# Moving the gates, the softplus limit and the norm scaling of a state-space stage between VectorE, ScalarE and GpSimd

## The chip, the core and the metric

The kernel runs on one core of a Trainium2 chip. The metric is the device time of one execution in microseconds (us). The engines of the core are TensorE (PE, with its weight loads as PEld), VectorE (DVE), ScalarE (ACT), GpSimd (POOL) and SyncE (SP, which only issues transfers here). Each runs its own instruction list in order; they meet through semaphores.

## The reference, cut to what matters

The whole program is a decoder of two layers over an input x of 4 batches, 512 positions and 256 channels. The change lies in one sublayer, four Mamba layers one after the other. One of them, with L the positions:

```python
u, z = split(x @ in_w)                       # 512 channels each
u = silu(causal_conv(u) + cb)
dt, Bm, Cm = split(u @ xpw)                  # 16, 16, 16
delta = softplus(dt @ dtw + dtb)
h[t] = exp(delta[t] * A) * h[t-1] + delta[t] * u[t] * Bm[t]     # 512 x 16 states
y[t] = sum_n h[t, :, n] * Cm[t, n] + u[t] * D
y = y * silu(z)                              # the gate
x = layer_norm(y @ ow + x) * ln_w + ln_b
```

## The kernel before, in words

`mamba` (from line 1805) works in 16 **turns**, one for each layer and batch (4 x 4). Channels lie on the 128 partitions in four chunks, positions along the free axis. A turn has 16 **units** k = 0 to 15. Units 0 to 7 take the channel chunks 0 and 1 (half 0), units 8 to 15 the chunks 2 and 3 (half 1); each unit takes two of the 16 states. A unit has two parts, a and b, one for each chunk of its half, of 128 x 1024 elements (2 states x 512 positions).

For each part ScalarE makes dA = exp(delta * A) (line 2128, two instructions), VectorE makes bx = delta*u * B into PSUM (line 2257) and scans h = dA * h + bx along the positions (line 2261), GpSimd multiplies h by C in place (line 2014, called hc below), and TensorE adds it into one PSUM bank per chunk with identity products (line 2364, y). Before units 0 and 8 the skip term u * D opens the banks (line 2359, D0 and D1). After unit 7 the banks hold the output of half 0 and after unit 15 that of half 1: `gate` on VectorE (line 2182) reads the two banks, multiplies by silu(z) and writes `yg`. `gate(it, 0)` stands after the scans of unit 8, `gate(it - 1, 1)` after those of unit 0 of the next turn. D1 and D0 wait for these gates, since they overwrite the banks. h has 4 buffers (a scan waits until y of the unit 4 back is added), dA has 2 (an exponential waits for the scan 2 back), and B and C of a unit arrive in 3 buffers of 1 MB: SP loads a unit's (line 1913) when hc of the unit 3 back is done.

Between the units, the same engines prepare the next turn j = it + 1 and finish the turn before; the order is written out by hand, as `if k == ...` in each engine's list. TensorE: input products for u after units 0 and 1, convolution after 2 and 3, projection after 4, rates after 5 and 6, z products after 7 and 9 (`z_part`; the two after 9 wait until ScalarE has taken the first two), the output product `out(it - 1)` after 10 (line 2330; it also waits for the last silu of z). ScalarE: the copies and silus that empty those banks, after units 3 to 6; `softplus1` (after 8 and 9) writes |x| into z and relu(x) into delta; `softplus2` (line 2070, after 9) runs exp(-z), ln(1 + .) and a relu that keeps the part of the logarithm above a limit; `silu_z` after 11 and 12; `softplus3` (line 2079, after 12) makes a polynomial for the small part, from z limited to 2^-8, in a square and an identity with bias (`sq`). VectorE does that limiting in `clip` (line 2178, a minimum over 2048 elements, after unit 9). GpSimd joins the parts: `large_part` after unit 10 (line 1981), `small_part` after 11 (line 1985, waits for `sq`), `rate_sum` after 12 (line 1990, gives delta) and `rate_input` after 13 (line 1994, gives delta*u).

The layer norm of a finished turn: ScalarE copies the output product into x (`residual`, after unit 13), VectorE takes statistics after unit 15, ScalarE a square root (`root`, line 2100, after unit 1), VectorE a reciprocal after unit 2, and GpSimd's `affine` (line 1996, after unit 3) scales four rows of 256 elements by mean and reciprocal (line 2000), then multiplies by the weight and adds the bias (lines 2004 and 2006). Ahead of the first turn the same steps run once without cover, with the joining done by VectorE (`first_rate`, line 2205).

Of the kernel before, what the change touches and what calls it, by code (L numbers as in the profile page):

```python
# [1804 lines left out]
def mamba(nc, g, m):  # L1805
# [9 lines left out]
    with ExitStack() as ctx:  # L1815
# [8 lines left out]
        shift = sb("mb_shift", [P, 4])  # L1824
# [12 lines left out]
        ln = ln_buffers(sb, "mb_ln", TPB)  # L1837
        fln = [ln_buffers(sb, f"mb_fln{i}", 2 * TPB) for i in range(2)]
# [15 lines left out]
        acf = signal("scalar_f", f"xT {each('u')} {each('v')} pr {each('d')} ze ln mx {each('z')}")  # L1854
        acs, act_ = signal("scalar_s", per("dA")), signal("scalar_t", "res lnsqrt")
        dvf, dvs = signal("vector_f", "zs"), signal("vector_s", per("bx", "sc"))
        acq, acd, dvg = signal("scalar_q", "sh sq"), signal("scalar_d", "du0a du0b du1a du1b"), signal("vector_g", "gate0 gate1")
        dvt = signal("vector_t", "lnstats lnmean lnrstd")
        pof, pos, pot = signal("rate", "ll pl dl du"), signal("pool_s", per("hc")), signal("affine", "ln lw lb", B)
# [29 lines left out]
        with nc.Block() as block:  # L1889
# [81 lines left out]
            def _(po):  # L1971
                tt = nc.gpsimd.tensor_tensor
                begin(po, pof, pos, pot)
# [21 lines left out]

                def affine(turn):
                    spread = lambda r: r[:, :].rearrange("p (o n) -> p o n", o=1).broadcast_to([P, TPB, D])
                    po.wait_ge(*dvt.at("lnrstd", turn))
                    for i in range(TPB):
                        s = nc.gpsimd.tensor_scalar(row(turn, i), row(turn, i), ln.mv[:, i, 0:1], ln.rstd[:, i:i + 1], ALU.subtract, ALU.mult)  # L2000
                    s.then_inc(*pot("ln"))
                    po.wait_ge(lw_in, 32 * layer(turn) + 32)
                    po.wait_ge(*pot.at("ln", turn))
# [4 lines left out]
                for it in range(TURNS):  # L2008
                    for k in us:
                        wait_bc(po, k, it)  # L2010
                        for c, part in enumerate("ab"):
                            po.wait_ge(*dvs.at(f"sc{k}{part}", it))
                            hk = h[k % NBUF][:, c, :, :]
                            tt(hk, hk, buffer(k, it)[:, 1, :, :], ALU.mult).then_inc(*pos(f"hc{k}{part}"))  # L2014
                        if it + 1 < TURNS and k == 10:
# [7 lines left out]
                        if it > 1 and k == 3:  # L2023
# [4 lines left out]
            def _(a):  # L2028
                av = nc.scalar.activation
                begin(a, acf, acs, acq, acd, act_, act2)  # L2030
# [20 lines left out]
                def silu_z(j, c):  # L2051
                    a.wait_ge(*(dvg.at("gate1", j - 2) if c >= CU else dvg.at("gate0", j - 1)))
# [1057 lines left out]
```

## Time and profile before

| | us |
|---|---|
| median of 3 runs | 3722.86 (3721.48 to 3722.92) |
| profiled execution | 3724.66 |
| its span, first to last instruction | 3722.9 |
| distance between two gates 0 of neighbouring turns, 2401.95 to 2523.72 | 121.77 |
| VectorE busy, whole span | 2872.0 (77%) |
| ScalarE busy | 1850.2 (50%) |
| GpSimd busy | 1987.2 (53%) |
| TensorE busy | 2960.9 (80%) |

The 16 turns lie between about 1357 and 3320 us of the span; the shares of the whole span mix them with other stages. In the page's slices, VectorE shows a 9 (90% or more busy) from the slice after the start of the turns to their end. A timeline row gives the start, the duration (from the first to the last instruction where several are merged, xN), the engine, the line, the operation with its output and inputs, and in brackets the idle time before it with what ended it.

### The profile page before, as it was taken

How to read it: one execution, taken by the hardware profiler on the slowest of the kernel's cores; microseconds unless marked ns; L12 is line 12 of the kernel's file. 1: busy time of each engine (PE TensorE's matmuls, PEld its weight loads, DVE VectorE, ACT ScalarE, POOL GpSimd, SP SyncE). 2: the span in 40 equal slices, each digit the busy share in tenths (PEclk: the TensorE clock that was granted, in tenths of full speed). 3: DMA queues.
4: the chain of work that ended last, by engine and by line, in shares of the span. 5: the costliest groups of instructions: out<-in, count | busy, mean ns of one | idle time of the engine just before them, and what ended most of it. 6: DMA issues, size and time to landing. Idle time of an engine off the chain costs nothing. (4 is left out here: it accounts for less than half of the span.)

```text
span 3722.9 us, 48371 instructions
## 1 busy us (share of the span) xinstructions
PE 2960.9 (80%) x18386; PEld 1614.7 (43%) x18386; DVE 2872.0 (77%) x3833; ACT 1850.2 (50%) x2899; POOL 1987.2 (53%) x1022
## 2 busy tenths in 40 slices
PE   8968899556599378988898889988898889558733
PEld 3447888433477233434343434334343434234412
DVE  3667676756211349999999999999999999987688
ACT  2433343124111057766776677657775677424334
POOL 0024554212300328788888888798878887842100
PEclk8878887678699689999999999999999999888856
DMA  1000000000333323444434343444444444430000
GB/s 49 0 1 4 4 4 3 7 20 0 124 123 126 77 94 134 156 141 155 150 133 149 129 173 134 148 142 143 155 150 137 143 137 145 138 105 12 2 20 23
DMA packets 120561, 343.54 MB, mean 92 GB/s; under 512 B 14875, under 2 KB 45554, under 8 KB 119570
## 3 DMA queue, kind: packets, MB, share of 16 engines
q1 hardware_dynamic: 114450, 331.91, 26.3%
q0 software_dynamic: 3072, 6.00, 0.8%
q8 instruction: 144, 2.36, 0.3%
q10 hardware_dynamic: 2816, 2.62, 0.2%
q14 instruction: 79, 0.65, 0.1%
HBM read 328.21 MB, written 14.68 MB: 92 GB/s over the span
## 5 line engine op out<-in xcount | busy, mean ns | idle before, releaser
L2014 POOL TENSOR_TENSOR mb_h<-mb_h,mb_BC 128x1024 f32<-128x1024 f32 x512 | 1212.0, 2386 | 407.1 <-DVE mb_h L2261 407.1
L2261 DVE TENSOR_TENSOR_SCAN mb_h<-mb_dA,mb_bx 128x1024 f32<-128x1024 f32 x512 | 1170.5, 2286 | 23.8 <-ACT mb_dA L2128 6.0
L2364 PE MATMUL mb_y<-mb_h,ident 128*128 128x512 f32 x2048 | 998.9, 627 | 216.4 <-POOL mb_h L2014 214.3
L2128 ACT ACTIVATE mb_dA<-mb_delta,mb_A 128x511 f32<-128x511 f32 x1024 | 664.9, 713 | 417.2 <-DVE mb_h L2261 412.1
L2364 PEld LDWEIGHTS mb_y<-mb_h,ident 128*128 128x128 f32 x2048 | 386.8, 198 | 792.1 <-issue 415.9
L2257 DVE TENSOR_TENSOR mb_bx<-mb_du,mb_BC 128x1024 f32<-128x1024 f32 x512 | 630.3, 1231 | 41.4 <-DMA mb_BC<-mamba_BC 4.5
L250 PE MATMUL mb_p<-mb_xT,mb_in_w 128*128 128x512 f32 x512 | 237.3, 607 | 23.2 <-ACT mb_sz L2054 16.7
L250 PE MATMUL mb_p<-mb_upad,mb_convd 128*128 128x512 f32 x512 | 225.0, 592 | 0.8 <-ACT mb_upad L2042 0.8
L1738 DVE TENSOR_TENSOR me_h<-me_s,me_p 128x320 f32<-128x320 f32 x64 | 31.2, 488 | 220.4 <-ACT me_s L1715 220.4
L1692 POOL DMA_INDIRECT me_y<-expert_results,slot x32 | 31.1, 971 | 258.4 <-DMA expert_results<-me_oe 248.9
L250 PEld LDWEIGHTS mb_p<-mb_xT,mb_in_w 128*128 128x128 f32 x512 | 98.8, 195 | 152.3 <-issue 117.9
L250 PEld LDWEIGHTS mb_p<-mb_upad,mb_convd 128*128 128x128 f32 x512 | 96.8, 189 | 124.1 <-issue 124.1
L250 PE MATMUL me_p<-me_xeT,me_W 128*128 128x320 f32 x512 | 141.5, 437 | 0.9 <-ACT me_xeT L1703 0.9
L889 DVE TENSOR_TENSOR rs_X<-rs_p,rs_X 128x128 f32<-128x128 f32 x320 | 89.3, 292 | 57.5 <-PE rs_p L1011 54.7
L753 POOL MEMSET rs_left<- 128x4 f32 x1 | 0.1, 105 | 237.4 <-SPq L736 237.4
L250 PE MATMUL mb_p<-mb_out_w,mb_yg 128*128 128x256 f32 x512 | 121.0, 379 | 0.0
L2128 ACT ACT_TABLE_LOAD x91 | 116.8, 1283 | 1.6
L250 PEld LDWEIGHTS me_p<-me_xeT,me_W 128*128 128x128 f32 x512 | 97.5, 192 | 43.7 <-issue 4.8
L2453 POOL TENSOR_TENSOR fa_A<-fa_E,fa_sm 128x512 f32<-128x512 f32 x32 | 35.7, 1120 | 149.7 <-DVE fa_sm L2580 146.9
L250 PEld LDWEIGHTS mb_p<-mb_out_w,mb_yg 128*128 128x128 f32 x512 | 97.3, 190 | 13.2
L805 ACT ACTIVATE rs_PQ<-rs_p 128x128 f32<-128x128 f32 (+1 forms) x256 | 67.7, 264 | 53.3 <-PE rs_p L1011 46.8
L1234 POOL TENSOR_TENSOR ca_A<-ca_E,ca_sm 128x512 f32<-128x512 f32 x32 | 33.2, 1042 | 106.8 <-DVE ca_sm L1335 102.2
(438 smaller groups left out, 5401.3 us busy)
## 6 DMA issues: line engine op xcount, KB each, us to landing
mb_BC<-mamba_BC SPq DMA_DIRECT2D x256, 1024.0 KB, 5.2
me_W<-in_L_ffn_W SPq DMA_DIRECT2D x24, 1024.0 KB, 9.4
mb_in_w<-in_L_attn_in_proj_w SPq DMA_DIRECT2D x4, 1024.0 KB, 8.1
mb_convd<-in_mamba_taps SPq DMA_DIRECT2D x4, 1024.0 KB, 10.2
expert_rows<-me_zero SPq DMA_DIRECT2D x1, 2560.0 KB, 10.1
x<-in_x SPq DMA_DIRECT2D x4, 512.0 KB, 6.2
me_xe<-expert_rows SPq DMA_DIRECT2D x8, 256.0 KB, 10.5
expert_results<-me_oe ACTq DMA_DIRECT2D x8, 256.0 KB, 7.5
```

The lines of the kernel that those rows point to most:

```text
L250: i = nc.tensor.matmul(out, lhsT, rhs, start=k == 0, stop=k == len(pairs) - 1)
L805: nc.scalar.activation(PQ[h][:, 0:n, :], bank[h][:, 0:2 * n * CH].rearrange("p (x t) -> p x t", x=n), ACT.Copy).then_inc(*act(f"n{h}{k}"))
L889: nc.vector.tensor_tensor(X[h][:, :, :], bank[4 + h][:, 0:P].rearrange("p (x i) -> p x i", x=2), X[h][:, :, :], ALU.add).then_inc(*dve(f"x ...
L1234: nc.gpsimd.tensor_tensor(A[:, u % NE, :, :], E[:, u % NE, :, :], sm[:, u % NE, :].rearrange("p (h o) -> p h o", o=1).broadcast_to([P, HC, ...
L1692: nc.gpsimd.indirect_dma_start(out=y[:, k, i, :], out_offset=None, in_=outs, in_offset=idx(k, i)).then_inc(gathered[i // TPB], 16)
L1738: nc.vector.tensor_tensor(h[:, k, :], s1[:, k % 2, :], bank[3 + 2 * (k % 2)][:, 0:CAP], ALU.mult).then_inc(*dve(f"h{k}"))
L2014: tt(hk, hk, buffer(k, it)[:, 1, :, :], ALU.mult).then_inc(*pos(f"hc{k}{part}"))
L2128: i = av(dA[k % 2][:, c, s, 1:], delta[:, it % 2, mc, 1:], ACT.Exp, scale=A[:, MC * layer(it) + mc, n:n + 1])
L2257: tt(full(bx), du[c][:, :].rearrange("p (o t) -> p o t", o=1).broadcast_to([P, SU, T]), buffer(k, it)[:, 0, :, :], ALU.mult).then_inc(*dvs ...
L2261: nc.vector.tensor_tensor_scan(flat(h[k % NBUF][:, c, :, :]), flat(dA[k % 2][:, c, :, :]), flat(full(bx)), 0.0, ALU.mult, ALU.add).then_in ...
L2364: i = mm(ybank[c][:, :], m.ident[:, :], h[k % NBUF][:, c, s, :], start=False, stop=e == HALF - 1 and s == SU - 1)
L2453: nc.gpsimd.tensor_tensor(A[:, u % NE, :, :], E[:, u % NE, :, :], sm[:, u % NE, :].rearrange("p (h o) -> p h o", o=1).broadcast_to([P, HC, ...
```

## The change

The minimum of `clip` on VectorE goes. ScalarE makes the same value as exp of minus (relu(z + ln 2^-8) - ln 2^-8), in a relu and a second exponential over 2048 elements (`small_exponential`, after unit 11); the first exponential now writes into `lnv`, and the logarithm and its relu (`large_log`) move from after unit 9 to after unit 10. The gates leave VectorE: ScalarE copies the two banks into `yg` (`copy_y`, after unit 9 for half 0, after unit 1 of the next turn for half 1) and GpSimd multiplies `yg` by silu(z) in place (after units 9 and 1). D1 and D0 wait for the copies in place of the gates. The scaling of the norm moves from GpSimd to ScalarE (`normalise`, after unit 4), with a small instruction on VectorE for -mean * reciprocal, and the rest of `affine` moves from after unit 3 to after unit 5. The last turn's gate 1 stays on VectorE (`last_gate`).

```diff
@@ tiles and signals
-        shift = sb("mb_shift", [P, 4])
+        shift = sb("mb_shift", [P, 5])
+        shifted = sb("mb_shifted", [P, TPB])
@@ GpSimd
+                def gate(it, half):
+                    po.wait_ge(*acy.at(f"y{half}", it))
+                    po.wait_ge(*acf.at("z3", it))
+                    y, s = (yg1[:, :, :], sz1[:, it % 2, :, :]) if half else (yg0[:, it % 2, :, :], sz0[:, :, :])
+                    tt(y, y, s, ALU.mult).then_inc(*pog(f"gate{half}"))
                 def affine(turn):
...
-                    po.wait_ge(*dvt.at("lnrstd", turn))
-                    for i in range(TPB):
-                        s = nc.gpsimd.tensor_scalar(row(turn, i), row(turn, i), ln.mv[:, i, 0:1], ln.rstd[:, i:i + 1], ALU.subtract, ALU.mult)
-                    s.then_inc(*pot("ln"))
                     po.wait_ge(lw_in, 32 * layer(turn) + 32)
-                    po.wait_ge(*pot.at("ln", turn))
+                    po.wait_ge(*act_.at("ln", turn))
...
+                        if it and k == 1:
+                            gate(it - 1, 1)
+                        if k == 9:
+                            gate(it, 0)
                         if it + 1 < TURNS and k == 10:
                             large_part(it + 1)
...
-                        if it > 1 and k == 3:
+                        if it > 1 and k == 5:
                             affine(it - 2)
@@ ScalarE
                 def silu_z(j, c):
-                    a.wait_ge(*(dvg.at("gate1", j - 2) if c >= CU else dvg.at("gate0", j - 1)))
+                    a.wait_ge(*(pog.at("gate1", j - 2) if c >= CU else pog.at("gate0", j - 1)))
...
                 def softplus2(j):
                     a.wait_ge(*acf.at("d3", j))
-                    av(z, z, ACT.Exp, scale=-1.0).then_inc(*acf("ze"))
+                    a.wait_ge(*pof.at("dl", j - 1))
+                    av(full(lnv), z, ACT.Exp, scale=-1.0).then_inc(*acf("ze"))
+
+                def large_log(j):
                     a.wait_ge(*acf.at("ze", j))
-                    a.wait_ge(*pof.at("dl", j - 1))
-                    av(full(lnv), z, ACT.Ln, bias=1.0).then_inc(*acf("ln"))
+                    av(full(lnv), full(lnv), ACT.Ln, bias=1.0).then_inc(*acf("ln"))
                     a.wait_ge(*acf.at("ln", j))
                     av(full(lnv), full(lnv), ACT.Relu, bias=shift[:, 0:1]).then_inc(*acf("mx"))
 
+                def small_exponential(j):
+                    a.wait_ge(*acf.at("ze", j))
+                    av(z, z, ACT.Relu, bias=shift[:, 4:5]).then_inc(*acf("zr"))
+                    a.wait_ge(*acf.at("zr", j))
+                    av(z, z, ACT.Exp, scale=-1.0, bias=shift[:, 4:5]).then_inc(*acf("zs"))
+
                 def softplus3(j):
-                    a.wait_ge(*dvf.at("zs", j))
+                    a.wait_ge(*acf.at("zs", j))
...
+                def copy_y(it, half):
+                    a.wait_ge(*pps.at(f"y{HALF * half + HALF - 1}", it))
+                    a.wait_ge(*ppt.at("out", it - 2))
+                    for c in range(CU):
+                        i = av(yg(it, half * CU + c), ybank[c][:, :], ACT.Copy)
+                    i.then_inc(*acy(f"y{half}"))
...
+                def normalise(turn):
+                    a.wait_ge(*dvt.at("lnshift", turn))
+                    for i in range(TPB):
+                        s = av(row(turn, i), row(turn, i), ACT.Identity, bias=shifted[:, i:i + 1], scale=ln.rstd[:, i:i + 1])
+                    s.then_inc(*act_("ln"))
...
                 softplus2(0)
+                large_log(0)
+                small_exponential(0)
                 softplus3(0)
...
+                        if it > 1 and k == 4:
+                            normalise(it - 2)
                         if more and k in (3, 4):
                             copy_u(j, 2 * k - 6)
...
                             softplus1(j, (2, 3))
+                        if k == 9:
+                            copy_y(it, 0)
+                        if more and k == 9:
                             softplus2(j)
+                        if more and k == 10:
+                            large_log(j)
+                        if more and k == 11:
+                            small_exponential(j)
                         if more and k in (11, 12):
                             silu_z(j, 2 * k - 22)
...
                         if it > 1 and k == 1:
                             root(it - 2)
+                        if it and k == 1:
+                            copy_y(it - 1, 1)
@@ VectorE
+                nc.vector.memset(shift[:, 4:5], float(np.log(SMALL)))
...
-                def clip(j):
-                    v.wait_ge(*acf.at("ln", j))
-                    tsc(z, z, SMALL, None, ALU.min).then_inc(*dvf("zs"))
-
-                def gate(it, half):
-                    v.wait_ge(*pps.at(f"y{HALF * half + HALF - 1}", it))
-                    v.wait_ge(*ppt.at("out", it - 2))
-                    v.wait_ge(*acf.at("z3", it))
+                def last_gate():
...
                     for c in range(CU):
-                        i = tt(yg(it, half * CU + c), ybank[c][:, :], sz(it, half * CU + c), ALU.mult)
-                    i.then_inc(*dvg(f"gate{half}"))
+                        i = tt(yg(turn, CU + c), ybank[c][:, :], sz(turn, CU + c), ALU.mult)
+                    i.then_inc(*pog("gate1"))
...
                     nc.vector.reciprocal(ln.rstd[:, :], ln.sd[:, :]).then_inc(*dvt("lnrstd"))
+                    v.wait_ge(*dvt.at("lnrstd", turn))
+                    stt(shifted[:, :], ln.mv[:, :, 0], -1.0, ln.rstd[:, :], ALU.mult, ALU.mult).then_inc(*dvt("lnshift"))
...
-                        if it and k == 0:
-                            gate(it - 1, 1)
-                        if k == HALF:
-                            gate(it, 0)
-                        if more and k == 9:
-                            clip(j)
@@ TensorE
                 def out(turn, free):
-                    t.wait_ge(*dvg.at("gate1", turn))
+                    t.wait_ge(*pog.at("gate1", turn))
...
                         if e == 0:
-                            t.wait_ge(*(dvg.at("gate0", it) if half else dvg.at("gate1", it - 1)))
+                            t.wait_ge(*(acy.at("y0", it) if half else acy.at("y1", it - 1)))

```

## Rows read from the trace of the kernel before

**Rows 1.** One turn by stretches: us, busy (instructions) of PE, PEld, DVE, ACT, POOL; PEclk, DMA, GB/s.

```profile
2401.95:2523.72 121.77, 108.60 (x265) 48.37 (x264) 117.66 (x79) 83.14 (x112) 102.35 (x43) 0.97 0.44 145
```

**Rows 2.** Timeline of VectorE, units 8 to 10 of a turn: start us, us, engine, line, operation.

```profile
2401.95 1.29 DVE L2187 TENSOR_TENSOR mb_yg<-mb_y,mb_sz 128x512 f32<-128x512 f32 x2 [0.64 <-PE mb_y L2364]
2403.16 1.22 DVE L2257 TENSOR_TENSOR mb_bx<-mb_du,mb_BC 128x1024 f32<-128x1024 f32 x1
...
2408.01 2.29 DVE L2261 TENSOR_TENSOR_SCAN mb_h<-mb_dA,mb_bx 128x1024 f32<-128x1024 f32 x1
2410.21 1.20 DVE L2180 TENSOR_SCALAR mb_upad<-mb_upad 128x2048 f32<-128x2048 f32 x1
2411.33 1.22 DVE L2257 TENSOR_TENSOR mb_bx<-mb_du,mb_BC 128x1024 f32<-128x1024 f32 x1
```

**Rows 3.** Timeline of VectorE, first unit of the next turn, and the next gate 0.

```profile
2463.68 1.29 DVE L2187 TENSOR_TENSOR mb_yg<-mb_y,mb_sz 128x512 f32<-128x512 f32 x2
2464.89 1.22 DVE L2257 TENSOR_TENSOR mb_bx<-mb_du,mb_BC 128x1024 f32<-128x1024 f32 x1
...
2523.72 1.29 DVE L2187 TENSOR_TENSOR mb_yg<-mb_y,mb_sz 128x512 f32<-128x512 f32 x2 [0.33 <-PE mb_y L2364]
```

**Rows 4.** Timeline of TensorE around units 9, 0, 3 and 4.

```profile
2415.51 3.60 PE L250 MATMUL mb_p<-mb_xT,mb_in_w 128*128 128x512 f32 x8
...
2461.66 1.98 PE L2364 MATMUL mb_y<-mb_h,ident 128*128 128x512 f32 x4 [0.34 <-POOL mb_h L2014]
2465.03 1.98 PE L2359 MATMUL mb_y<-mb_u,mb_diagD 128*128 128x512 f32 x4 [1.38 <-DVE mb_yg L2187]
...
2484.02 7.03 PE L250 MATMUL mb_p<-mb_upad,mb_convd 128*128 128x512 f32 x16
...
2503.42 1.98 PE L2364 MATMUL mb_y<-mb_h,ident 128*128 128x512 f32 x4 [0.33 <-POOL mb_h L2014]
```

**Rows 5.** Timeline of ScalarE, units 9 to 13 of the same turn.

```profile
2399.92 1.91 ACT L2072 ACTIVATE mb_upad<-mb_upad 128x2048 f32<-128x2048 f32 x1
...
2405.09 2.00 ACT L2077 ACTIVATE mb_lnv<-mb_lnv,mb_shift 128x2048 f32<-128x2048 f32 x1
...
2417.12 2.71 ACT L2128 ACTIVATE mb_dA<-mb_delta,mb_A 128x511 f32<-128x511 f32 x4
...
2424.16 2.00 ACT L2084 ACTIVATE mb_poly<-mb_poly,mb_shift 128x2048 f32<-128x2048 f32 x1
...
2427.47 2.56 ACT L2128 ACTIVATE mb_dA<-mb_delta,mb_A 128x511 f32<-128x511 f32 x4
```

**Rows 6.** Timeline of ScalarE, the root and unit 4 of the next turn.

```profile
2458.26 0.30 ACT L2102 ACTIVATE mb_ln_sd<-mb_ln_mv,mb_shift 128x4 f32<-128x4 f32 x1
...
2480.57 1.06 ACT L2042 ACTIVATE mb_upad<-mb_p 128x512 f32<-128x512 f32 x2
```

**Rows 7.** Timeline of GpSimd, units 9 to 15 and 0.

```profile
2410.37 3.26 POOL L2014 TENSOR_TENSOR mb_h<-mb_h,mb_BC 128x1024 f32<-128x1024 f32 x1 [1.17 <-DVE mb_h L2261]
...
2429.99 4.18 POOL L1985 TENSOR_TENSOR mb_poly<-mb_poly,mb_upad 128x2048 f32<-128x2048 f32 x1
...
2452.32 13.91 POOL L2014 TENSOR_TENSOR mb_h<-mb_h,mb_BC 128x1024 f32<-128x1024 f32 x6
```

**Rows 8.** Timeline of VectorE, first scans of units 12 and 13.

```profile
2427.14 2.29 DVE L2261 TENSOR_TENSOR_SCAN mb_h<-mb_dA,mb_bx 128x1024 f32<-128x1024 f32 x1
...
2434.41 2.29 DVE L2261 TENSOR_TENSOR_SCAN mb_h<-mb_dA,mb_bx 128x1024 f32<-128x1024 f32 x1
```

**Rows 9.** Groups by line, 1428 to 3255 us (15 turns): busy, mean ns | idle before, releaser.

```profile
L2014 POOL TENSOR_TENSOR mb_h<-mb_h,mb_BC 128x1024 f32<-128x1024 f32 x481 | 1139.0, 2388 | 294.0 <-DVE mb_h L2261 294.0
...
L2128 ACT ACT_TABLE_LOAD x87 | 111.6, 1283 | 1.5
```

**Rows 10.** Timeline of VectorE ahead of the first turn.

```profile
1348.82 2.29 DVE L2209 TENSOR_TENSOR mb_poly<-mb_poly,mb_upad 128x2048 f32<-128x2048 f32 x1 [1.64 <-ACT mb_poly L2084]
```

**Rows 11.** The page's part 6: count, KB each, median us from issue to landing.

```profile
mb_BC<-mamba_BC SPq DMA_DIRECT2D x256, 1024.0 KB, 5.2
```

More of the change, by code:

```diff
@@ L1853, in mamba @@
         pps = signal("tensor_s", "D0 " + " ".join(f"y{k}" for k in us[:HALF]) + " D1 " + " ".join(f"y{k}" for k in us[HALF:]))
[L1854 to L1859, printed above, removed]
+        acf = signal("scalar_f", f"xT {each('u')} {each('v')} pr {each('d')} ze ln mx zr zs {each('z')}")
+        acs, act_ = signal("scalar_s", per("dA")), signal("scalar_t", "res lnsqrt ln")
+        dvs = signal("vector_s", per("bx", "sc"))
+        acq, acd, acy, pog = signal("scalar_q", "sh sq"), signal("scalar_d", "du0a du0b du1a du1b"), signal("scalar_y", "y0 y1"), signal("gate", "gate0 gate1")
+        dvt = signal("vector_t", "lnstats lnmean lnrstd lnshift")
+        pof, pos, pot = signal("rate", "ll pl dl du"), signal("pool_s", per("hc")), signal("affine", "lw lb", B)
         dve2, act2 = Steps(sem("mb_vector2"), "res " + LN_VECTOR), Steps(sem("mb_scalar2"), LN_SCALAR)
@@ L1972, in _ @@
                 tt = nc.gpsimd.tensor_tensor
-                begin(po, pof, pos, pot)
+                begin(po, pof, pos, pot, pog)
                 nc.gpsimd.memset(upad[:, :, 0:DCONV - 1], 0.0).then_inc(padded, 1)
@@ L2029, in _ @@
                 av = nc.scalar.activation
-                begin(a, acf, acs, acq, acd, act_, act2)
+                begin(a, acf, acs, acq, acd, acy, act_, act2)
                 def copy_x(j):
@@ L2159, in _ @@
                 root(TURNS - 2)
+                normalise(TURNS - 2)
                 ln_scalar(nc, a, dve2, act2, 0, fln[0])
@@ L2168, in _ @@
                 flat = lambda t: t.rearrange("p s t -> p (s t)")
-                begin(v, dvf, dvs, dvg, dvt, dve2)
+                begin(v, dvs, dvt, dve2)
                 v.wait_ge(prepared, 2)
@@ L2174, in _ @@
                 nc.vector.memset(shift[:, 3:4], 13.0 / 16.0)
+                nc.vector.memset(shift[:, 4:5], float(np.log(SMALL)))
                 tsc(full(A), full(A), -1.0, None, ALU.mult).then_inc(prepared, 1)
                 v.wait_ge(prepared, 3)
-                def clip(j):
-                    v.wait_ge(*acf.at("ln", j))
-                    tsc(z, z, SMALL, None, ALU.min).then_inc(*dvf("zs"))
-                def gate(it, half):
-                    v.wait_ge(*pps.at(f"y{HALF * half + HALF - 1}", it))
-                    v.wait_ge(*ppt.at("out", it - 2))
-                    v.wait_ge(*acf.at("z3", it))
+                def last_gate():
+                    turn = TURNS - 1
+                    v.wait_ge(*pps.at(f"y{UN - 1}", turn))
+                    v.wait_ge(*ppt.at("out", turn - 2))
+                    v.wait_ge(*acf.at("z3", turn))
+                    v.wait_ge(*pog.at("gate0", turn))
                     for c in range(CU):
-                        i = tt(yg(it, half * CU + c), ybank[c][:, :], sz(it, half * CU + c), ALU.mult)
-                    i.then_inc(*dvg(f"gate{half}"))
+                        i = tt(yg(turn, CU + c), ybank[c][:, :], sz(turn, CU + c), ALU.mult)
+                    i.then_inc(*pog("gate1"))
                 def statistics(turn):
                     v.wait_ge(*act_.at("res", turn))
-                    v.wait_ge(*pot.at("ln", turn - 1))
+                    v.wait_ge(*act_.at("ln", turn - 1))
                     for i in range(TPB):
@@ L2222, in last_affine @@
                         s = tsc(row(turn, i), row(turn, i), ln.mv[:, i, 0:1], ln.rstd[:, i:i + 1], ALU.subtract, ALU.mult)
-                    s.then_inc(*pot("ln"))
+                    s.then_inc(*act_("ln"))
                     v.wait_ge(lw_in, 32 * layer(turn) + 32)
-                    v.wait_ge(*pot.at("ln", turn))
+                    v.wait_ge(*act_.at("ln", turn))
                     tt(tiles(turn), tiles(turn), spread(lnw), ALU.mult).then_inc(*pot("lw"))
@@ L2240, in last_norm @@
                     ln_vector(nc, v, m, dve2, act2, i, fln[i], x, x)
-                clip(0)
                 first_rate()
@@ L2274, in _ @@
                 add_input(0)
-                gate(TURNS - 1, 1)
+                last_gate()
                 last_norm(0)
```

## The prediction

> **What bounds the kernel now.** I read the slices of the page first: VectorE is the only engine that stays at 90% or more through all the turns. One turn on its own says the same [rows 1]: of 121.77 us, VectorE is busy for 117.66, TensorE for 108.60, GpSimd for 102.35, ScalarE for 83.14. So VectorE sets the pace, but two others have only 13 and 19 us to spare, and a share of a turn does not tell where in the turn the spare time lies. That is read from the timelines: ScalarE is filled without a gap from unit 9 to unit 12 (2399.92 to 2426.16) [rows 5], GpSimd from `small_part` after unit 11 to unit 0 of the next turn (2429.99 to 2466.23) [rows 7], TensorE nearly so from D0 to the end of half 0 (the only wait I found there is 0.33 us) [rows 4]. These three full stretches follow one another in time. That is the point on which my forecast turns.
>
> **What VectorE is spared.** Taken as the time by which the next instruction starts late, not as busy time. Gate 0: 0.64 idle, then 1.21 from its start to the next start, less 0.13 that usually stands there: 1.7 us [rows 2]. Gate 1: 1.21 less about 0.1, so 1.1 us [rows 3]. Clip: the scan before it ends at 2410.30 and the next product starts at 2411.33 where 0.1 is usual: 0.9 us, though its row says 1.20, since it starts under the scan's end [rows 2]. The added instruction for -mean * reciprocal has four elements; it cannot be a gain, and as the nearest row, the ScalarE root of four elements, takes 0.30, I put it at 0.25 (0 to 0.5) [rows 6]. Together 3.45 us a turn. If VectorE went on setting the pace, turns would take 118.3 us.
>
> **What ScalarE is given.** In `small_exponential` a relu and an exponential over 2048 elements: 2.00 and 1.91 [rows 5]. In `copy_y` two copies from PSUM to SBUF, twice a turn: 1.06 each time [rows 6]. `normalise`: four rows of 256 elements, between the 0.30 of a four-element instruction and half of the 2.71 that four of 511 take, so 1.2 to 2.7; I take 1.7 by length [rows 5, 6]. This one lies at unit 4 ahead of `copy_u`, whose copies end at 2481.63 and are wanted by the convolution at 2484.02 [rows 4, 6]: 2.4 us of cover. The low end and my value cost nothing, the high end 0.3 us a turn. Table loads, 1.283 us each, stay as many as they are, since each exp, ln and silu keeps a neighbour of another kind [rows 9].
>
> The trace gives the clip as 1.20 us on VectorE and the two instructions in its place as 3.91 on ScalarE [rows 2, 5]. The Trainium skill, in ScalarE: Activation LUTs, section "Rules for kernel authors", says to put min, max, add and mul on VectorE and not on ScalarE. By the busiest engine alone the move would gain 0.9 us a turn; by that rule it should be undone, and the trace agrees on the durations.
>
> **What GpSimd is given.** Two gates of 1024 elements at the price of hc, 2.39 on average [rows 9]; below that nothing is seen, and 3.26 is the most, beside the clip, which goes [rows 7]. Four scalings leave it (four instructions, about the same 4.8 us). Its total stays; no transfer moves, but each load of B and C waits for an hc, so whatever makes GpSimd late makes a load late by as much. A load lands 5.2 us after issue [rows 11].
>
> **The new waits, and what they close.** `copy_y` for half 0 waits for y of unit 7, in front of `softplus2`. Before, ScalarE began that exponential at 2399.92, though the half's output was there only at about 2401.9, when gate 0 started [rows 2, 5]. Now queued behind that wait are the exponential, dA of unit 10, logarithm and all up to `sq`. `small_part` waits for `sq`, and hc 12 to 15 are queued behind it. y of unit 15 needs hc 15, `copy_y` for half 1 needs that y, D0 needs the copy, and TensorE's work from D0 leads to y of unit 7. So there is a closed loop over TensorE, ScalarE and GpSimd in which no VectorE instruction stands. Its length:
> - D0 to the output of half 0: 2465.03 to 2523.72, less the 0.33 wait, 58.4 [rows 3, 4];
> - ScalarE from there to `sq`: the old chain 2399.92 to 2426.16 is 26.2, plus copies 1.06, relu 2.00, exponential 1.91: 31.2 [rows 5, 6];
> - GpSimd from `small_part` to the end of hc 15, back to back: 2429.99 to 2461.6 (four of the six hc merged in the last row), 31.6 [rows 7];
> - the last products of y: 2.0 [rows 4]; the copies 1.1 [rows 6].
>
> Sum 124.3 us a turn. Before, the loop was open at ScalarE: VectorE's gate, and not ScalarE, waited for y. A turn cannot be shorter than the loop, so it grows from 121.77 to 124.3, by 2.5 us, whatever VectorE saves.
>
> VectorE will show the loop as waits for dA. All ScalarE work up to dA of unit 12 shifts by the later start (2.03 from 2399.92 to 2401.95), the copies and 3.91: 7.0 us. dA 12a, ready before at about 2418.5 (half of its row), is ready at about 2425.5; its scan stood at 2427.14 and would stand at 2424.5 with gate 0 and clip gone: 1.0 us of waiting. dA 13a is ready at 2435.8 in place of 2428.8; its scan at 2434.41 would stand at 2432.8: 3.0 us [rows 5, 8]. The z products after unit 9, which started at 2415.51 as soon as the first silus allowed, also start 7 us later [rows 4], but y 10, queued behind them, has until unit 14.
>
> **Sum.** 15 turns have the loop: 15 * 2.5 = 38. The last turn prepares nothing and only loses gate 0: -1.7. Ahead of the first turn relu, exponential and one table load for it stand in line, while VectorE waits there for ScalarE [rows 10]: 2.00 + 1.91 + 1.28 = +5.2. The tail keeps gate 1 and its chain: 0. In all +41.5. The profiled execution took 3724.66, 0.05% over the median of 3722.86; its span is 3722.9. From the median: **3764 us**.
>
> **Rivals.**
> 1. *Faster.* VectorE stays the bound because ScalarE's burst fits: 15 * -3.45 - 1.7 + 5.2 = -48, 3675 us. For it: ScalarE is busy for only 83 of 122 us. It needs the loop to be 6 us shorter than my sum, and each of its pieces is read from a full stretch. Chance 0.11.
> 2. *Only late exponentials.* The loop has slack that I don't see (y of unit 7 earlier), and VectorE alone pays 4.0 of waiting for 3.45 saved: +0.55 * 15 - 1.7 + 5.2 = +12, 3735 us; between 3722 and 3748 with the unknown ends. Chance 0.17, of it 0.07 within 0.2%.
> 3. *One table load fewer.* After the logarithm another load stands before the next exponential: 87 loads on line 2128 in 15 turns are nearly 6 a turn, and none is missing at that place [rows 9]. If one went, the loop would be 1.28 shorter: 3745 us. Chance 0.03. The Trainium skill, ScalarE: Activation LUTs, section "Table sets: the hidden batching unit", says that ln and then exp need one load, as one set holds both; the trace disagrees.
> 4. *Much slower.* GpSimd, 3 us later than before at `small_part` (`sq` at 2433.2, where it started at 2429.99) [rows 7], makes the loads for units 0 to 2 late on top, with 5.2 us each to landing [rows 11]. It decides once a load is issued less than that before VectorE wants it; at 1 us for each of three loads, 45 us more: 3809 us. Chance 0.07.
>
> The forecast keeps 0.62, between 3745 and 3790: the loop at 124.3 may be off by 1 us to either side (the 0.33, the length of `normalise`, the signal times that I left out). The range 3722 to 3790 holds the forecast, rival 2 and rival 3, 0.82. About 0.2%, 7.4 us, can be told from no change here: faster 0.11, same 0.07, slower 0.82.
>
> **What would show it.** Gate 0 to gate 0 no longer exists on VectorE, so the turn is read from D1 to D1: 124 to 125 us if the loop holds, 118 for rival 1. VectorE should show waits for dA of some 15 us for unit 12 and 45 for unit 13 in all, GpSimd a wait of about 6 us a turn in `small_part` for ScalarE, ScalarE waits for y in both `copy_y`. If VectorE shows no idle time, or ScalarE does not wait for TensorE at `copy_y`, the forecast fails.

## The result and the profile after

| | before | after |
|---|---|---|
| median of 6 runs each, us | 3722.17 (3715.36 to 3731.17) | 3764.52 (3757.28 to 3772.63) |
| profiled execution, its span | 3724.66, 3722.9 | 3757.28, 3755.5 |
| one turn, D1 to D1, mean of the first 14 | 121.79 | 124.35 |

The changed kernel takes 1.0114 times as long [1.0097, 1.0131]: 42 us more, and 3764 was forecast. The profiled execution is the shortest of its six. In its trace the stretch ahead of the turns ends 8.4 us earlier than in the trace of before (the last ScalarE instruction of `softplus1` for turn 0 ends at 1327.93 in place of 1336.37), in code that the diff leaves alone. So I compare the turns and their start, not the spans.

First the page's head and its part 1 (engine, busy us, share, instructions).

```profile
span 3755.5 us, 48462 instructions
...
PE 2962.7 (79%) x18383; PEld 1634.2 (44%) x18386; DVE 2847.9 (76%) x3772; ACT 1965.9 (52%) x3053; POOL 1971.8 (53%) x993
```

VectorE is busy for 24 us less than before (2872.0), ScalarE for 116 more (1850.2), GpSimd for 15 less (1987.2). The work has moved as the diff says, and the kernel is slower. The answer must lie in the idle time, so next come the costliest groups, part 5 of the page; behind the last bar stands the idle time just before them and what ended most of it.

```profile
L2303 DVE TENSOR_TENSOR_SCAN mb_h<-mb_dA,mb_bx 128x1024 f32<-128x1024 f32 x512 | 1170.4, 2286 | 80.5 <-ACT mb_dA L2158 63.8
...
L250 PE MATMUL mb_p<-mb_xT,mb_in_w 128*128 128x512 f32 x512 | 272.0, 681 | 153.8 <-ACT mb_sz L2061 147.4
...
L1986 POOL TENSOR_TENSOR mb_poly<-mb_poly,mb_upad 128x2048 f32<-128x2048 f32 x15 | 62.5, 4168 | 83.8 <-ACT mb_poly L2099 83.8
```

The scans now wait for dA. TensorE's z products wait for ScalarE's silus, and `small_part` on GpSimd (line 1986) waits for the root of ScalarE's chain, where before it ran without a gap [rows 7]. The view of waits, over the turns, counts them (us in total, times, longest):

```profile
PE mb_p L250 <- ACT mb_sz L2061: 117.2, 14, 8.4
...
ACT mb_yg L2112 <- PE mb_y L2400: 113.6, 30, 6.7
...
POOL mb_poly L1986 <- ACT mb_poly L2099: 83.8, 15, 7.5
...
DVE mb_h L2303 <- ACT mb_dA L2158: 58.6, 29, 3.7
...
PE mb_y L2395 <- ACT mb_yg L2112: 18.8, 16, 1.2
...
DVE mb_bx L2299 <- DMA mb_BC<-mamba_BC: 8.3, 15, 1.1
```

ScalarE waits 30 times for y at its copies (line 2112), twice a turn; GpSimd 15 times, once a turn, for 5.6 us on average; VectorE 29 times for dA, 58.6 us in all. These are the places that the forecast named. The loads of B and C add 8.3 us in all.

Now one turn, engine by engine, as the forecast cut it. ScalarE's timeline (start, us, engine, line, operation; in brackets the idle time before and its releaser):

```profile
2418.44 1.09 ACT L2112 ACTIVATE mb_yg<-mb_y 128x512 f32<-128x512 f32 x2 [1.96 <-PE mb_y L2400]
...
2447.41 2.00 ACT L2099 ACTIVATE mb_poly<-mb_poly,mb_shift 128x2048 f32<-128x2048 f32 x1
...
2483.20 1.08 ACT L2112 ACTIVATE mb_yg<-mb_y 128x512 f32<-128x512 f32 x2 [5.12 <-PE mb_y L2400]
...
2498.78 2.07 ACT L2129 ACTIVATE x<-x,mb_shifted,mb_ln_rstd 128x256 f32<-128x256 f32 x4 [1.12 <-DVE mb_shifted L2246]
...
2542.41 1.09 ACT L2112 ACTIVATE mb_yg<-mb_y 128x512 f32<-128x512 f32 x2 [2.07 <-PE mb_y L2400]
```

GpSimd's timeline of the same turn:

```profile
2449.49 4.17 POOL L1986 TENSOR_TENSOR mb_poly<-mb_poly,mb_upad 128x2048 f32<-128x2048 f32 x1 [4.97 <-ACT mb_poly L2099]
...
2471.83 16.24 POOL L2017 TENSOR_TENSOR mb_h<-mb_h,mb_BC 128x1024 f32<-128x1024 f32 x7
...
2496.37 2.35 POOL L2017 TENSOR_TENSOR mb_h<-mb_h,mb_BC 128x1024 f32<-128x1024 f32 x1 [0.29 <-DVE mb_h L2303]
```

And TensorE's:

```profile
2481.18 1.99 PE L2400 MATMUL mb_y<-mb_h,ident 128*128 128x512 f32 x4 [0.32 <-POOL mb_h L2017]
2484.33 1.98 PE L2395 MATMUL mb_y<-mb_u,mb_diagD 128*128 128x512 f32 x4 [1.17 <-ACT mb_yg L2112]
...
2538.67 3.70 PE L2400 MATMUL mb_y<-mb_h,ident 128*128 128x512 f32 x8
```

The reader can walk round the loop once. From the copies of y 7 (2418.44) to the end of `sq` (2449.41) ScalarE takes 31.0. GpSimd starts 0.08 later; four of the seven hc merged in its second row end at 2471.83 + 4/7 * 16.24 = 2481.1, 31.6 after its start. The products of y 15 take 2.0, the copies 1.1, and from D0 (2484.33) to the end of y 7 (2538.67 + 3.70 = 2542.37) TensorE takes 58.0. The next copies of y 7 start at 2542.41, 123.97 after the first. At every step the next engine starts within 0.1 us of the end of the one before. That the stretches themselves are full, the busy times by window show (start and end, length, then busy us and instructions of PE, PEld, DVE, ACT, POOL, the granted clock, DMA share, GB/s):

```profile
2484.33:2542.37 58.04, 58.04 (x133) 24.29 (x134) 56.21 (x33) 39.94 (x60) 43.61 (x20) 1.00 0.50 166
2418.44:2449.41 30.97, 22.61 (x54) 10.57 (x53) 29.38 (x17) 30.72 (x30) 23.19 (x9) 0.89 0.39 136
2449.49:2481.11 31.62, 25.74 (x75) 13.49 (x73) 27.84 (x23) 18.55 (x29) 31.62 (x12) 0.95 0.28 99
```

In the first TensorE is busy for all of 58.04 us, in the second ScalarE for 30.72 of 30.97, in the third GpSimd for all of 31.62. VectorE has idle time in each of the three. TensorE's granted clock in its own stretch is 1.00, so a lower clock is not what makes that stretch long.

The mean turn, 124.35, is 0.4 us longer than this one. TensorE's stretch takes 58.03 us in each of the first 14 turns; the 0.4 arises in two other places. In six of them ScalarE waits 0.10 to 0.61 us for a z product in the middle of its stretch, which then takes 31.2 to 31.7. In two (125.23 and 125.21) the products of y 14 and 15 follow 3.92 us of idle time on TensorE, the granted clock is 0.50 (the 1.2 GHz level) for 3.4 us of them, and y 15 ends 1.3 us later. One of these two, in TensorE's timeline and by window:

```profile
1977.62 8.92 PE L2400 MATMUL mb_y<-mb_h,ident 128*128 128x512 f32 x16 [3.92 <-POOL mb_h L2017]
...
1977.80:1981.21 3.41, 3.41 (x5) 1.35 (x6) 3.33 (x2) 3.38 (x6) 3.41 (x2) 0.50 0.06 22
```

### The profile page after: what moved, and what is told of

Read it like the earlier page. It is cut to its first block and busy times, and to the rows that moved or that the text cites. A ratio compares the mean times of both kernels' runs of the same rounds, so it can differ in the third digit from the quotient of the medians.

```text
span 3755.5 us, 48462 instructions
## 1 busy us (share of the span) xinstructions
PE 2962.7 (79%) x18383; PEld 1634.2 (44%) x18386; DVE 2847.9 (76%) x3772; ACT 1965.9 (52%) x3053; POOL 1971.8 (53%) x993
## 5 line engine op out<-in xcount | busy, mean ns | idle before, releaser
L2017 POOL TENSOR_TENSOR mb_h<-mb_h,mb_BC 128x1024 f32<-128x1024 f32 x512 | 1199.9, 2359 | 376.2 <-DVE mb_h L2303 376.1
L2400 PE MATMUL mb_y<-mb_h,ident 128*128 128x512 f32 x2048 | 969.3, 618 | 128.4 <-POOL mb_h L2017 127.9
L2158 ACT ACTIVATE mb_dA<-mb_delta,mb_A 128x511 f32<-128x511 f32 x1024 | 656.5, 712 | 133.2 <-DVE mb_h L2303 121.1
L250 PE MATMUL mb_p<-mb_xT,mb_in_w 128*128 128x512 f32 x512 | 272.0, 681 | 153.8 <-ACT mb_sz L2061 147.4
L250 PEld LDWEIGHTS mb_p<-mb_xT,mb_in_w 128*128 128x128 f32 x512 | 111.2, 221 | 307.0 <-ACT mb_sz L2061 160.7
L1738 DVE TENSOR_TENSOR me_h<-me_s,me_p 128x320 f32<-128x320 f32 x64 | 31.2, 487 | 220.3 <-ACT me_s L1715 220.3
L1986 POOL TENSOR_TENSOR mb_poly<-mb_poly,mb_upad 128x2048 f32<-128x2048 f32 x15 | 62.5, 4168 | 83.8 <-ACT mb_poly L2099 83.8
```

The costliest lines, as they stand in the source:

```text
L250: i = nc.tensor.matmul(out, lhsT, rhs, start=k == 0, stop=k == len(pairs) - 1)
L1986: tt(full(poly), full(poly), z, ALU.mult).then_inc(*pof("pl"))
L2158: i = av(dA[k % 2][:, c, s, 1:], delta[:, it % 2, mc, 1:], ACT.Exp, scale=A[:, MC * layer(it) + mc, n:n + 1])
L2400: i = mm(ybank[c][:, :], m.ident[:, :], h[k % NBUF][:, c, s, :], start=False, stop=e == HALF - 1 and s == SU - 1)
```

## The experiments

The turn, D1 to D1, says more than the total, which also holds the stretch ahead of the turns. A figure of a turn below is the mean of the first 14; "steady" is the mean from the fourth to the fourteenth, once the start has worn off. Ratios are to the kernel before, run on the same chip.

**1. The exponential ahead of the copy.** The changed kernel with one step of ScalarE's list moved, so that the wait for y no longer stands in front of the exponential:

```diff
-                        if k == 9:
-                            copy_y(it, 0)
                         if more and k == 9:
                             softplus2(j)
+                        if k == 9:
+                            copy_y(it, 0)
```

> After unit 9 the first exponential of the softplus stands ahead of the copies of y, not behind them; nothing else differs from the changed kernel, and no engine has more or less work. Loop theory (a turn is as long as the closed chain of TensorE from D0 to y of unit 7, the copies, ScalarE to sq, GpSimd to hc 15, y of unit 15, the copies): the exponential of 1.9 us runs while ScalarE waits for y of unit 7, so the loop and each turn lose 1.9 us, 122.4 in place of 124.3, 28 us in all: 3736. Rival (ScalarE or GpSimd simply has too much work): the work is the same, so the time is that of the changed kernel within 5 us, 3760 to 3770.

Measured 3744.52 us, ratio 1.0054 [1.0036, 1.0071]; turns 122.72. VectorE's waits for dA fall from 58.6 to 33.6 us (view of waits):

```profile
DVE mb_h L2303 <- ACT mb_dA L2158: 33.6, 16, 2.9
```

No instruction was removed or made shorter, and 1.6 us of each turn went, where the loop gives the exponential's 1.9. The loop theory holds; the rival, that ScalarE or GpSimd simply has too much work, falls. The total is 17.7 us over this round's before (3726.87), where 14 were expected. The missing 0.3 us a turn are in ScalarE's timeline: the second turn takes 122.16, 1.8 less than the 123.97 above; from the fourth on ScalarE waits 0.33 to 0.61 us for a z product inside its stretch, which the loop's sum does not contain:

```profile
2441.99 0.60 ACT L2061 ACTIVATE mb_sz<-mb_p 128x512 f32<-128x512 f32 x1 [0.60 <-PE mb_p L250]
```

**2. The limit back on VectorE.** The changed kernel without relu and second exponential; `clip` stands after unit 10, gates and norm scaling stay moved:

```diff
-                def small_exponential(j):
...
+                def clip(j):
+                    v.wait_ge(*acf.at("ln", j))
+                    tsc(z, z, SMALL, None, ALU.min).then_inc(*dvf("zs"))
...
+                        if more and k == 10:
+                            clip(j)
```

> The limit of the softplus goes back to VectorE (a minimum over 2048 elements after unit 10); gates and norm scaling stay moved, the logarithm stays after unit 10. Loop theory: relu and exponential, 3.9 us, leave the loop, 124.3 - 3.9 = 120.4 a turn against 121.8 before; with the start back as it was 15 to 22 us faster than before: about 3703. Rival (ScalarE's added work sets the loss): half of the added 8 us of ScalarE work a turn is still there, so half of the loss of 42 us stays: about 3743.

Measured 3711.35 us, ratio 0.9964 [0.9951, 0.9977]; steady turns 121.11. Now the kernel is faster than before, by 13 us by the ratio and 15.5 by the medians, where 15 to 22 were expected, and the turn is longer than the loop's 120.4. VectorE waits almost nowhere:

```profile
DVE mb_bx L2295 <- DMA mb_BC<-mamba_BC: 1.1, 2, 0.6
DVE mb_h L2299 <- ACT mb_dA L2151: 0.9, 1, 0.9
```

With the loop at 120.4 and turns of 121.11, some other thing bounds, and an engine that does not wait is that thing: VectorE with its own work. By my working it should have needed less.

**3. The limit alone.** The kernel before, with only the limit moved to ScalarE (and with it the logarithm to after unit 10):

```diff
-                def clip(j):
-                    v.wait_ge(*acf.at("ln", j))
-                    tsc(z, z, SMALL, None, ALU.min).then_inc(*dvf("zs"))
...
+                def small_exponential(j):
+                    a.wait_ge(*acf.at("ze", j))
+                    av(z, z, ACT.Relu, bias=shift[:, 4:5]).then_inc(*acf("zr"))
+                    a.wait_ge(*acf.at("zr", j))
+                    av(z, z, ACT.Exp, scale=-1.0, bias=shift[:, 4:5]).then_inc(*acf("zs"))
```

> The kernel before with nothing but the softplus limit moved to ScalarE (relu and second exponential after unit 11, logarithm after unit 10); gates stay on VectorE, norm scaling on GpSimd. Loop theory: ScalarE does not wait for y, so the loop over ScalarE is open; VectorE loses the clip (0.9 a turn) but gate 1 then waits about as much longer for y of unit 15, behind GpSimd's full stretch: turns of 121.5 to 121.9, and 5 us at the start, 3722 to 3732. Rival (ScalarE's added work sets the loss): 3.9 of the 8 us added per turn, so half the loss: about 3743, with waits for dA of units 12 and 13.

Measured 3730.16 us, ratio 1.0017 [1.0003, 1.0031]; turns 122.3. The time is the one that the loop theory gave (3722 to 3732), the turns are longer than its 121.5 to 121.9: without the wait for y in ScalarE's list the longer chain costs little. VectorE has no wait for dA; it waits for y at its gates instead, where before it was 7.7 us in 12 times:

```profile
DVE mb_yg L2198 <- PE mb_y L2372: 28.7, 25, 2.6
```

The 0.5 us a turn over before were not taken apart further.

**4. Both: limit back, exponential ahead of the copy.** The edits of 1 and 2 together.

> Both edits on the changed kernel: the limit back on VectorE and the first exponential ahead of the copies. Loop theory: the loop is 124.3 - 3.9 - 1.9 = 118.5, under VectorE's own 119 a turn (121.8 less the gates at 2.8), so VectorE sets the pace again without waits for dA: about 3683, 1.05% faster than before. Rival (ScalarE's added work): as with the limit alone back, about 3743; if VectorE's gates were worth nothing, 3720.

Measured 3708.65 us, ratio 0.9944 [0.9924, 0.9964]; steady turns 121.13, not 119. This is a miss, and the most useful run of the set: the loop was shortened by 1.9 us against run 2, and the turn stayed the same to 0.02 us. All that VectorE waits for in the turns is this:

```profile
DVE mb_ln_rstd L2239 <- ACT mb_ln_sd L2118: 0.4, 1, 0.4
```

So a piece of VectorE's own work was longer than I had counted. Its timeline at unit 2 shows which:

```profile
2467.13 0.15 DVE L2239 RECIPROCAL mb_ln_rstd<-mb_ln_sd 128x4 f32<-128x4 f32 x1
2467.31 2.35 DVE L2241 SCALAR_TENSOR_TENSOR mb_shifted<-mb_ln_mv,mb_ln_rstd 128x4 f32<-128x4 f32 x1
2469.58 1.22 DVE L2295 TENSOR_TENSOR mb_bx<-mb_du,mb_BC 128x1024 f32<-128x1024 f32 x1
```

The instruction for -mean * reciprocal, with four elements in each partition, takes 2.35 us. GpSimd's timeline has the partner:

```profile
2467.29 2.36 POOL L2017 TENSOR_TENSOR mb_h<-mb_h,mb_BC 128x1024 f32<-128x1024 f32 x1 [0.30 <-DVE mb_h L2299]
```

This hc starts 0.02 us before it and ends 0.01 us before it. (Of the three turns that "steady" leaves out one, 118.23, looked at first like a turn without that cost. Runs 7 and 8 have 118.23 at the same place, with none of it, so that turn prices nothing.)

**5. The small instruction in four pieces.** The changed kernel, but with one tensor as input of each piece, the mean and the reciprocal being its two pointer scalars:

```diff
-                    stt(shifted[:, :], ln.mv[:, :, 0], -1.0, ln.rstd[:, :], ALU.mult, ALU.mult).then_inc(*dvt("lnshift"))
+                    for i in range(TPB):
+                        s = tsc(shifted[:, i:i + 1], ln.mv[:, i, 0:1], ln.rstd[:, i:i + 1], -1.0, ALU.mult, ALU.mult)
+                    s.then_inc(*dvt("lnshift"))
```

> The changed kernel with the small instruction for -mean * reciprocal (two tensors in SBUF, 2.35 us for 4 elements in the trace) written as four instructions with one tensor and one column each. Loop theory: VectorE has slack in the changed kernel, since the loop over TensorE, ScalarE and GpSimd sets the turn, so what VectorE gets back here is worth nothing: turns of 124 to 125, the time of the changed kernel within 6 us (about 42 over before). Rival (the small instruction is most of the loss): 2.2 us in 14 turns come back, 31 us, about 11 over before.

Measured 3770.33 us, ratio 1.0131 [1.0106, 1.0155]; turns 124.45. The groups by line show the pieces at 0.207 us each, four a turn in place of 2.35:

```profile
L2247 DVE TENSOR_SCALAR mb_shifted<-mb_ln_mv,mb_ln_rstd 128x1 f32<-128x1 f32 x56 | 8.1, 207 | 0.5
```

The view of waits shows where the 1.8 us a turn went: the wait for dA grew from 58.6 to 83.2 us, 24.6 in 14 turns.

```profile
DVE mb_h L2305 <- ACT mb_dA L2158: 83.2, 33, 3.6
```

VectorE was relieved, and the turn did not get shorter. That is the loop theory from the other side.

**6. The norm scaling alone.** The kernel before, with the four scalings moved to ScalarE and the added instruction on VectorE:

```diff
-                    for i in range(TPB):
-                        s = nc.gpsimd.tensor_scalar(row(turn, i), row(turn, i), ln.mv[:, i, 0:1], ln.rstd[:, i:i + 1], ALU.subtract, ALU.mult)
...
+                        s = av(row(turn, i), row(turn, i), ACT.Identity, bias=shifted[:, i:i + 1], scale=ln.rstd[:, i:i + 1])
...
+                    stt(shifted[:, :], ln.mv[:, :, 0], -1.0, ln.rstd[:, :], ALU.mult, ALU.mult).then_inc(*dvt("lnshift"))
```

> The kernel before with the norm scaling alone moved to ScalarE (with the small instruction for -mean * reciprocal on VectorE, and the affine part after unit 5). VectorE sets the pace there. If the 2.35 us of the small instruction are its own wait for GpSimd, turns grow by 2.2, to 124.0, 31 us over before in 14 turns. Rival (it only fills time in which VectorE would have stood anyway, and gains from the shorter affine part): turns of 121.8, 0 to 3 us from before.

Measured 3739.11 us, ratio 1.0044 [1.0027, 1.006]; steady turns 123.2, 1.4 over before and between the two expectations. Where VectorE bounds, this part alone costs: the time between the two scans around the small instruction grows from 3.69 to 5.92, by 2.23. Of it 0.5 on average come back at gate 0 (5.17 to 4.64; in the turn of the rows above 5.39 to 4.64), where the wait for y 7 has all but gone, and 0.3 at the loads: 4.5 us in ten waits before, none here. One wait for y is left:

```profile
DVE mb_yg L2193 <- PE mb_y L2372: 1.5, 1, 1.5
```

I take that to follow from `affine`, which now stands two units later in GpSimd's list, but did not separate it.

**7. The gates alone, and the exponential ahead of the copy.** Run 4 with the norm scaling back on GpSimd after unit 3 as before; `normalise` and the small instruction are gone:

```diff
+                    for i in range(TPB):
+                        s = nc.gpsimd.tensor_scalar(row(turn, i), row(turn, i), ln.mv[:, i, 0:1], ln.rstd[:, i:i + 1], ALU.subtract, ALU.mult)
...
-                        if it > 1 and k == 5:
+                        if it > 1 and k == 3:
                             affine(it - 2)
...
-                        if it > 1 and k == 4:
-                            normalise(it - 2)
```

Of the change, only the gates on ScalarE and GpSimd are left, with logarithm and clip one unit later than before.

> As the run with limit back and exponential ahead, and with the norm scaling back on GpSimd after unit 3: of the change, only the gates stay moved. The small instruction on VectorE is gone. If it held the turns of that run at 121.1, they fall by 2.2 to 118.9, VectorE without waits: about 1.2% under before. Rival (something else holds 121.1, or GpSimd's longer affine part makes loads late): 120 to 121.

Measured **3681.97 us, ratio 0.9886 [0.9867, 0.9906]**; turns 119.16. This is the best version, 1.1% faster than before. A turn loses 2.6 us against 121.79, close to the 1.7 and 1.1 that the prediction took for gates 0 and 1. Against the 118.9 that was expected 0.3 are left; VectorE waits for little, most of it this, 0.3 a turn:

```profile
DVE mb_bx L2287 <- DMA mb_BC<-mamba_BC: 4.4, 11, 1.1
```

**8 and 9. The pieces, with the limit back.** Run 8 is run 4, run 9 is run 2, each with the four pieces of run 5.

> As the run with limit back and exponential ahead, but -mean * reciprocal as four instructions with one tensor and one column each; norm scaling stays on ScalarE. If the long small instruction comes from its two inputs in SBUF beside GpSimd, four of about 0.15 us cost 0.3 to 0.6 a turn: turns of 119.2 to 119.6. Rival (any small instruction behind the reciprocal has to wait there, for instance for the reciprocal's result): 121 and more.

Measured 3693.87 us, ratio 0.9933 [0.9915, 0.995]; steady turns 119.39, where run 4 had 121.13. The pieces alone give back 1.74 us a turn here, where VectorE bounds; run 7, without any, is steady at 119.21. The time between the scans is 4.14 against 3.69 without them.

> The limit back on VectorE, copies still ahead of the first exponential, and -mean * reciprocal as four instructions of one input. VectorE alone would need 119.4 a turn (measured with the exponential ahead). The loop sum of the prediction gives 124.3 - 3.9 = 120.4, now above VectorE's own time. Loop theory: turns of 120.2 to 120.8, with VectorE waiting about 1 us a turn, and ScalarE waiting for y at both copies. Rival (without the limit on ScalarE the loop no longer matters): 119.4, as with the exponential ahead.

Measured 3701.88 us, ratio 0.9931 [0.9913, 0.9948]; turns 120.57, where the loop without relu and exponential is 124.35 - 3.9 = 120.4 and VectorE's work, as in run 8, would be 119.4. Its shortest turns, 120.02 to 120.09, are 3.9 below the 123.97 of the turn shown. The loop bounds again, and the waits for dA and for B and C, 0.9 and 1.1 us in run 2, are back:

```profile
DVE mb_h L2301 <- ACT mb_dA L2151: 10.8, 13, 2.2
DVE mb_bx L2297 <- DMA mb_BC<-mamba_BC: 8.7, 15, 1.1
```

**10. The multiplications on VectorE.** The changed kernel with `gate` moved from GpSimd's list to the same places of VectorE's; the copies stay on ScalarE, so both inputs now lie in SBUF.

```diff
@@ GpSimd
-                        if it and k == 1:
-                            gate(it - 1, 1)
-                        if k == 9:
-                            gate(it, 0)
...
@@ VectorE
+                        if it and k == 1:
+                            gate(it - 1, 1)
+                        if k == 9:
+                            gate(it, 0)
```

> The changed kernel with the two multiplications of the gates back on VectorE (both inputs and the output in SBUF, 1024 elements), the copies from PSUM still on ScalarE. If instructions of VectorE with two inputs in SBUF have to wait for the GpSimd instruction that is running, the two rows show 1.2 us plus up to 2.4 of waiting each, 2.4 to 3.6 us; if not, 1.23 each as the products beside them. Time: VectorE has 120.3 of its own in a turn of 124.3, so with 1.23 each it stays in the loop's shadow, 124 to 125 a turn and the changed kernel's time; with 3.6 each it would reach 127, 30 to 40 us more.

Measured 3767.9 us, ratio 1.0108 [1.009, 1.0126]; turns 124.27 against 124.35. VectorE was given back two instructions a turn, 1.20 us each, and the turn did not change. Together with run 5 this shows the loop: with 1.8 us less work on VectorE or 2.4 more, the turn stays at 124.3 to 124.5. Only ScalarE's piece of the loop was shortened in these runs; the lengths of TensorE's and GpSimd's pieces are read from the timelines. How the gate fared beside hc is told in the last section.

## Why the prediction was right, point by point

**The bound.** The forecast said that the new waits close a loop over TensorE, ScalarE and GpSimd, and that VectorE's saving can't shorten it. Runs 1, 5, 9 and 10 show it: what is taken from the loop shortens the turn, what is taken from or given to VectorE does not. Its pieces:

| piece | forecast | the turn shown above |
|---|---|---|
| D0 to the end of y 7 | 58.4 | 58.0 |
| ScalarE, copies to `sq` | 31.2 | 31.0 |
| GpSimd, `small_part` to hc 15 | 31.6 | 31.6 |
| products of y 15, copies | 2.0 + 1.1 | 2.0 + 1.1 |
| hand-offs | left out | 0.3 |
| turn | 124.3 | 123.97; mean 124.35 |

**The sum.** From the first scan of the turns to the last it is 36.7 us more (1945.93 to 1982.67), forecast 38 - 1.7 = 36.3. At the start, from `softplus1` to the first product of delta*u and B, 20.42 us became 25.76, +5.3 against +5.2. After the last scan 416.6 became 415.6, against 0. Together +41.1; forecast +41.5; by the medians +42.3.

That it fits to half a microsecond is luck. The runs of the changed kernel scatter over 15 us. The pieces of the loop come to 123.97, 0.3 under the forecast's 124.3, and the 0.4 by which the mean turn exceeds them are waits for z products and a lower clock at y 15, which the forecast put at nothing (it had the z products late by 7 us without a price). The 15 loops and the last turn's -1.7 did not come as forecast either: of the 15 distances D1 to D1, 14 grew, by 35.9 in all, the fifteenth did not (119.43 and 119.33), the stretch from the first scan to the first D1 shrank by 0.9 and that from the last D1 to the last scan grew by 1.8.

**The waits.** VectorE's waits for dA were put at 15 us for unit 12 and 45 for unit 13 and came to 11.5 and 47.1, 58.6 in all. In the turn shown they are 0.34 and 2.95, forecast 1.0 and 3.0 (VectorE's timeline; the last three rows of the first group and the row of the last turn bear on the next point):

```profile
2441.97 2.29 DVE L2303 TENSOR_TENSOR_SCAN mb_h<-mb_dA,mb_bx 128x1024 f32<-128x1024 f32 x1 [0.34 <-ACT mb_dA L2158]
...
2452.16 2.29 DVE L2303 TENSOR_TENSOR_SCAN mb_h<-mb_dA,mb_bx 128x1024 f32<-128x1024 f32 x1 [2.95 <-ACT mb_dA L2158]
...
2496.21 0.15 DVE L2244 RECIPROCAL mb_ln_rstd<-mb_ln_sd 128x4 f32<-128x4 f32 x1
2496.40 2.35 DVE L2246 SCALAR_TENSOR_TENSOR mb_shifted<-mb_ln_mv,mb_ln_rstd 128x4 f32<-128x4 f32 x1
2498.67 1.22 DVE L2299 TENSOR_TENSOR mb_bx<-mb_du,mb_BC 128x1024 f32<-128x1024 f32 x1
...
3342.20 0.16 DVE L2246 SCALAR_TENSOR_TENSOR mb_shifted<-mb_ln_mv,mb_ln_rstd 128x4 f32<-128x4 f32 x1
```

GpSimd's wait was put at about 6 us a turn and is 5.6. The rival of a freer VectorE (3675) fell with these waits. That of late exponentials alone (3735) has the same waits for dA; it fell with the turn, which grew by 2.56 us and not by its 0.55, and with runs 5 and 10, where VectorE's own work changed and the turn did not. The loads, late by 8.3 us in all against 4.5 before, never became what the fourth needs; table loads are 187 in the stage as before, against the third.

**The step that was wrong: the small instruction.** The prediction put -mean * reciprocal at 0.25 us, 0 to 0.5, by a ScalarE instruction of as many elements. It takes 2.35, and the slot between the scans grows by 2.23. The groups by line, for this one and for `normalise`:

```profile
L2246 DVE SCALAR_TENSOR_TENSOR mb_shifted<-mb_ln_mv,mb_ln_rstd 128x4 f32<-128x4 f32 x14 | 32.9, 2349 | 0.5
...
L2129 ACT ACTIVATE x<-x,mb_shifted,mb_ln_rstd 128x256 f32<-128x256 f32 x56 | 29.0, 589 | 15.7 <-DVE mb_shifted L2246 15.7
```

With it VectorE's spare time is 3.45 + 0.25 - 2.23 = 1.5 us a turn, not 3.45. The total did not notice since VectorE was not the bound: the turn has room for it. But "118.3 if VectorE set the pace", and with it rival 1's 3675 us, was wrong. Run 4 shows what it would have come to: with the clip (0.9) back and the wait out of ScalarE's way it stops at 121.13, and 118.3 + 0.9 + (2.23 - 0.25) is 121.2. Had the loop been short enough, my faster rival would still have missed by 2 us a turn.

**`normalise`** was put at 1.7 (1.2 to 2.7). The four take 2.07 in the turn shown, and wait 1.12 for the small instruction. The 2.07 is inside the bounds; with the wait it is 3.2, more than the 2.4 of cover that the prediction read, and still TensorE's piece of the loop did not grow (58.0).

## What to carry to other kernels

Before work is moved off the busiest engine, follow each new wait round through the other engines: if it comes back to its start without touching the busiest engine, its length is the least that a turn can take, whatever the busy shares say. When such a loop closes, look first for work that merely stands behind the new wait and can go ahead of it (run 1), and keep the part of the change that pays (the gates, run 7) apart from the parts that lengthen the loop. A small instruction should be priced by a row of the same form of operands on the same engine, beside the same neighbours, not by its number of elements.

## What the runs showed of the hardware that was not expected

In these runs a VectorE instruction with two tensor inputs in SBUF and an hc on GpSimd do not run side by side: whichever starts first holds the other back. The small instruction comes 0.02 to 0.03 us after an hc in 14 turns, in the turn shown at 2496.40 against 2496.37, and ends with it, after 2.35 us. In the last turn it comes when only 0.14 us of an hc is left, and takes 0.16 (row 3342.20 above); and it takes 0.16 once more behind the turns, with GpSimd idle:

```profile
3358.29 0.16 DVE L2246 SCALAR_TENSOR_TENSOR mb_shifted<-mb_ln_mv,mb_ln_rstd 128x4 f32<-128x4 f32 x1
```

Split into pieces with one tensor input it is not held (0.207 each, run 5), and neither are the scan and the product with B, each of which has one of its two inputs in PSUM. Run 10 has the other order, at all 31 gates. VectorE's timeline:

```profile
2428.76 1.20 DVE L2215 TENSOR_TENSOR mb_yg<-mb_yg,mb_sz 128x1024 f32<-128x1024 f32 x1
2429.88 1.22 DVE L2295 TENSOR_TENSOR mb_bx<-mb_du,mb_BC 128x1024 f32<-128x1024 f32 x1
```

And GpSimd's, one hc earlier and the one beside it:

```profile
2425.69 2.35 POOL L2011 TENSOR_TENSOR mb_h<-mb_h,mb_BC 128x1024 f32<-128x1024 f32 x1 [1.67 <-DVE mb_h L2299]
2428.93 3.25 POOL L2011 TENSOR_TENSOR mb_h<-mb_h,mb_BC 128x1024 f32<-128x1024 f32 x1 [0.88 <-DVE mb_h L2299]
```

The multiplication, first by 0.17 us, takes its 1.20; the hc takes 3.25 where the one before took 2.35. As the gate is never second, this run does not show it waiting; the 2.4 to 3.6 us that were expected for that case stay untested for an instruction of this size. Before the change an hc was held in the same way beside the clip: 3.26 against 2.39 on average [rows 7, 9], with the clip first by 0.16 us in all 15 turns; I read it as the price of that neighbour alone and not as a rule. But the clip has one tensor input, as the pieces of run 5 have. So having one tensor input does not by itself keep a VectorE instruction from holding hc back; what sets the clip (2048 elements for each partition, 1.20 us) off from the pieces (one element, 0.207 us) was not tested. The Trainium skill has it in SBUF — State Buffer, section "Who interferes with whom": the second SBUF input of a VectorE instruction goes through a port shared with GpSimd, an exclusive lock that the first to start holds for its whole instruction. The trace agrees in both orders, 2.35 against 0.16 and 3.25 against 2.35.
